# Two changes around the second attention: the place of the shift row in the queue, and a new second output projection

**Trace summary.** One profiled execution on the slowest core, in us unless ns is written; L12 is line 12 of the kernel. 1 busy time (PEld: TensorE's weight loads), 2 busy tenths in 40 slices (PEclk: granted clock), 3 DMA queues, 4 the chain that ended last, 5 costly groups with the idle time before them and its releaser, 6 DMA issues. The chain is left out here.

```text
span 3834.3 us, 64458 instructions
## 1 busy us (share of the span) xinstructions
PE 2977.1 (78%) x20107; PEld 1311.3 (34%) x20108; DVE 2419.3 (63%) x3442; ACT 1841.6 (48%) x2929; POOL 1435.8 (37%) x984
## 2 busy tenths in 40 slices
PE   3999999999999966699825999999669420838983
PEld 1333333333333326333321222222246320525661
DVE  5666666666666623788867899999543459334532
ACT  2555555555555520344533888889524430443331
POOL 0887787787787740100000010101036307520000
PEclk9999999999999987899956999999879755969955
DMA  2011111111111123200014222222111202130012
GB/s 78 28 43 50 38 43 50 38 43 50 38 43 50 38 94 122 52 1 0 1 54 108 56 47 55 55 48 55 50 51 45 65 30 92 47 93 16 8 38 66
DMA packets 264326, 189.82 MB, mean 50 GB/s; under 512 B 146165, under 2 KB 208494, under 8 KB 263400
## 3 DMA queue, kind: packets, MB, share of 16 engines
q1 hardware_dynamic: 255720, 172.58, 16.0%
q0 software_dynamic: 8512, 16.11, 1.3%
HBM read 102.26 MB, written 66.44 MB: 44 GB/s over the span
## 5 line engine op out<-in xcount | busy, mean ns | idle before, releaser
L312 POOL TENSOR_TENSOR attn_esum<-attn_esum,attn_prob 128x1024 f32<-128x1024 f32 x384 | 904.5, 2355 | 126.1 <-ACT attn_prob L463 105.2
L523 DVE TENSOR_REDUCE attn_half_max<-attn_peek 128x2 f32<-128x1024 f32 x512 | 627.0, 1225 | 439.0 <-PE attn_peek L350 439.0
L463 ACT ACTIVATE attn_prob<-attn_score 128x1024 f32<-128x1024 f32 x512 | 512.4, 1021 | 331.5 <-PE attn_score L333 330.8
L842 DVE TENSOR_REDUCE attn_half_max<-attn_peek 128x2 f32<-128x1024 f32 x512 | 588.1, 1218 | 51.4 <-PE attn_peek L761 51.2
L825 ACT ACTIVATE attn_prob<-attn_score 128x512 f32<-128x512 f32 x1024 | 556.1, 596 | 111.7 <-PE attn_score L775 99.1
L381 PE MATMUL attn_acc<-attn_prob,attn_v 128*64 128x512 f32 x2048 | 496.2, 605 | 0.1
L791 PE MATMUL attn_acc<-attn_prob,attn_v 128*32 128x256 f32 x4096 | 338.9, 404 | 9.1 <-ACT attn_out L817 7.6
L1616 POOL DMA_INDIRECT sorted_x<-attn_sent_rows,attn_send x64 | 62.5, 977 | 599.8 <-PE attn_score L775 564.3
L761 PE MATMUL attn_peek<-attn_ke,attn_qe 48*128 48x512 bf16 x1024 | 208.7, 404 | 44.2 <-DMA attn_ke<-k 32.0
L775 PE MATMUL attn_score<-attn_qe,attn_ke 49*128 49x512 bf16 x1024 | 206.7, 400 | 37.1 <-DMA attn_qe<-max 29.9
L350 PE MATMUL attn_peek<-attn_hi 64*128 64x512 f16 x1024 | 200.0, 387 | 44.8 <-DVE attn_half_max L523 44.8
(11 more groups left out here) (453 smaller groups left out, 4603.3 us busy)
## 6 DMA issues: line engine op xcount, KB each, us to landing
attn_xb<-attn_x_all SPq DMA_DIRECT2D x66, 256.0 KB, 2.5
attn_invB<-inv SPq DMA_DIRECT2D x64, 256.0 KB, 4.0
o<-attn_out SPq DMA_DIRECT2D x32, 512.0 KB, 2.6
out_o<-o SPq DMA_DIRECT2D x8, 2048.0 KB, 8.9
mix_f<-picked SPq DMA_DIRECT2D x16, 512.0 KB, 7.1
experts_x<-sorted_x SPq DMA_DIRECT2D x112, 65.0 KB
attn_qe<-q SPq DMA_DIRECT2D x192, 32.0 KB
attn_ke<-k SPq DMA_DIRECT2D x192, 32.0 KB
```

The source lines that it names most:

```text
L312: nc.gpsimd.tensor_tensor(own, before, prob[:, u % NPROB, :, :], ALU.add).then_inc(added, 1)
L463: nc.scalar.activation(prob[:, u % NPROB, :, :], score[:, u % 2, :, :], ACT.Exp).then_inc(exped, 1)
L523: V.tensor_reduce(half_max[:, half, :, t], peek[:], AX.X, ALU.max, negate=True).then_inc(maxed, 1)
L842: V.tensor_reduce(half_max[:, half, PAIR * pair:PAIR * (pair + 1), t], peek[:, m % NPEEK, :, :], AX.X, ALU.max, negate=True).then_inc(maxe ...
```

**Timings so far.**

| what | us |
|---|---|
| time, median of 3 | 3836.93 |
| the profiled execution, its own time / its span | 3835.93 / 3834.3 |
| attention of the second layer, first and last score matmul start | 2094.5, 2741.5 |
| projection "out1", first load issued / last bias addition starts | 2749.67 / 2810.25 |
| first load of the experts' stage issued | 2811.65 |
| a 256 KB broadcast load of inverses in the first attention (L250), issue to landing | 4.0 |
| the loads of "out1" (L923, L926), issue to landing, median | 2.9, 3.2 |
| mean granted TensorE clock, 2090 to 2747 / 2747 to 2811 | 0.95 / 0.50 |

**Computes.**

```python
def _L1_attn_ref(x, W_qkv, b_qkv, W_out, b_out):
    q, k, v = jnp.split(x @ W_qkv + b_qkv, 3, axis=2)   # each to (B, N, 16, 8)
    ...
    energy = jnp.einsum('bqhe,bkhe->bqhk', q, k)
    attn = jax.nn.softmax(energy, axis=-1) / sqrt(E)
    out = jnp.einsum('bihv,bvhd->bihd', attn, v)
    out = out.reshape(B, N, E)
    return out @ W_out + b_out
```

**Patch.** In the attention, the sums are stored as one row of each head (row 8 of its block) in a tensor of 16 rows; and in `body`, the shift row of half 1 is sent ahead of the stores of the previous item's half 1. The second output projection is a new function: it loads all sums at once as 128 x 512, inverts them once, stores them, and loads each chunk's inverses with every head's row spread over its 8 partitions; `o` and `inv` hold all tokens, and the accumulator has four buffers.

```diff
--- before.py
+++ after.py
@@ -693,11 +693,11 @@
             def store(i, half):
                 b, g = i // NG, i % NG
                 sp.wait_ge(read_out, NQ * i + half + 1)
-                for n, dst in enumerate((o_d, l_d)):
+                for first, count, dst in ((0, R, o_d), (R, 1, l_d)):
                     for h in range(HG):
-                        sp.dma_start(dst.rearrange("(g h r) t -> h g r t", h=HG, r=R)[
+                        sp.dma_start(dst.rearrange("(g h r) t -> h g r t", h=HG, r=count)[
                                          h, bass.ds(g, 1), :, bass.ds(b * SEQ + half * CH, CH)].rearrange("a r t -> (a r) t"),
-                                     out[h * COL + n * R:h * COL + (n + 1) * R, half, :]).then_inc(stored[half], DMA)
+                                     out[h * COL + first:h * COL + first + count, half, :]).then_inc(stored[half], DMA)
 
             def body(i, slot, first, final, aside):
                 if not final:
@@ -707,9 +707,9 @@
                     if not first:
                         sp.wait_ge(weighed, U * i)
                     load_v(i + 1, 1 - slot)
+                shift(i, slot, 1)
                 if not first:
                     store(i - 1, 1)
-                shift(i, slot, 1)
                 aside()
                 store(i, 0)
                 if not final:
@@ -972,6 +972,76 @@
                     ins = nc.vector.tensor_tensor(own, own, y[:, slot, :, :], ALU.add)
                 ins.then_inc(summed, 1)
             iterations(dve, body)
+
+
+def divided_projection(nc, name, o_d, sums_d, inv_d, scale, w, bias, s):
+
+
+    HEADS = sums_d.shape[0]
+    HD = P // HEADS
+    assert TOK == HD * CH
+    with Stage(nc, name) as st:
+        o, inv, sums = st.sb("o", [P, TOK]), st.sb("inv", [P, TOK]), st.sb("sums", [P, CH])
+        wt, bias_b = st.sb("wt", [P, D]), st.sb("bias_b", [P, D])
+        acc = st.ps("acc", [P, 4, TPC, D])
+        w_in, bias_in, sums_in, inv_out = (st.sem(n) for n in ("w_in", "bias_in", "sums_in", "inv_out"))
+        o_in, inv_in = ([st.sem(f"{n}{i}") for i in range(NCH)] for n in ("o_in", "inv_in"))
+        inverted, scaled, divided, projected, summed = (st.sem(n) for n in ("inverted", "scaled", "divided", "projected", "summed"))
+        block = st.block()
+
+        @block.sync
+        def _(sp):
+            pieces = lambda a: a.rearrange("h (n t) -> (h n) t", n=HD)
+            sp.dma_start(sums[:], pieces(sums_d)).then_inc(sums_in, DMA)
+            sp.dma_start(wt[:], w).then_inc(w_in, DMA)
+            sp.dma_start(bias_b[:], broadcast_rows(bias)).then_inc(bias_in, DMA)
+            for i in range(NCH // 2):
+                sp.dma_start(o[:, i * CH:(i + 1) * CH], o_d[:, i * CH:(i + 1) * CH]).then_inc(o_in[i], DMA)
+            sp.wait_ge(inverted, 1)
+            sp.dma_start(pieces(inv_d), sums[:]).then_inc(inv_out, DMA)
+            sp.wait_ge(inv_out, DMA)
+            for i in range(NCH):
+                own = slice(i * CH, (i + 1) * CH)
+                sp.dma_start(inv[:, own], inv_d[:, own].unsqueeze(1).to_broadcast([HEADS, HD, CH])).then_inc(inv_in[i], DMA)
+                if i >= NCH // 2:
+                    sp.dma_start(o[:, own], o_d[:, own]).then_inc(o_in[i], DMA)
+
+        @block.tensor
+        def _(pe):
+            pe.wait_ge(scaled, 1)
+            for i in range(NCH):
+                pe.wait_ge(divided, i + 1)
+                if i >= 4:
+                    pe.wait_ge(summed, i - 3)
+                for t in range(TPC):
+                    last = nc.tensor.matmul(acc[:, i % 4, t, :], o[:, i * CH + t * P:i * CH + (t + 1) * P], wt[:], start=True, stop=True)
+                last.then_inc(projected, 1)
+
+        @block.vector
+        def _(dve):
+            V = nc.vector
+
+            def divide(i):
+                dve.wait_ge(o_in[i], DMA)
+                dve.wait_ge(inv_in[i], DMA)
+                own = slice(i * CH, (i + 1) * CH)
+                V.tensor_tensor(o[:, own], o[:, own], inv[:, own], ALU.mult).then_inc(divided, 1)
+
+            def add_bias(i):
+                dve.wait_ge(projected, i + 1)
+                V.tensor_tensor(s[:, i * TPC:(i + 1) * TPC, :], acc[:, i % 4, :, :], bias_b[:].unsqueeze(1).to_broadcast([P, TPC, D]),
+                                ALU.add).then_inc(summed, 1)
+
+            dve.wait_ge(sums_in, DMA)
+            V.reciprocal(sums[:], sums[:]).then_inc(inverted, 1)
+            dve.wait_ge(w_in, DMA)
+            V.tensor_scalar(wt[:], wt[:], scale, None, ALU.mult).then_inc(scaled, 1)
+            dve.wait_ge(bias_in, DMA)
+            divide(0)
+            for i in range(NCH):
+                if i + 1 < NCH:
+                    divide(i + 1)
+                add_bias(i)
 
 
 def combine_stage(nc, name, ident, x, s, s_norm, f_d, f_turned, f_norm, x_out, xn_d, xnT):
@@ -2897,14 +2967,14 @@
 
 
         q1, k1 = scratch("q1", [3, P, TOK], BF16), scratch("k1", [3, P, TOK], BF16)
-        v1, o1, sums1 = scratch("v1", [4, TOK, 32]), scratch("o1", [P, TOK]), scratch("sums1", [P, TOK])
+        v1, o1, sums1 = scratch("v1", [4, TOK, 32]), scratch("o1", [P, TOK]), scratch("sums1", [16, TOK])
         dispatch(1, "top2", BLOCKS, "Wg bg")
         project_l1(nc, xnT, a["L1_attn_W_qkv"], a["L1_attn_b_qkv"], q1, k1, v1)
         with ExitStack() as held:
             weights = ExpertWeights(held, nc, "experts1", inputs("L1_ffn_", "W1 b1 W2 b2"))
             narrow_attention_stage(nc, ident, q1, k1, v1, o1, sums1, scratch("max1", [2, 2, 16, P], BF16),
                                    lambda st: RowScatter(st, s, send, pick_weight, sorted_x, weights, picked[1]))
-            output_projection(nc, "out1", o1, sums1, D ** -0.5, a["L1_attn_W_out"], a["L1_attn_b_out"], False, s)
+            divided_projection(nc, "out1", o1, sums1, scratch("inv1", [16, TOK]), D ** -0.5, a["L1_attn_W_out"], a["L1_attn_b_out"], s)
             sorted_experts(1, BLOCKS, weights)
         combine_stage(nc, "mix1", ident, x, s, None, picked[0], False, (a["L1_ffn_gamma"], a["L1_ffn_beta"], 1e-5), None, None, xnT)
```

**Effect.** The edit saved 1.7% of the run time.

| what | before | after |
|---|---|---|
| time, median (range), us | 3838.32 (3836.32 to 3841.73) | 3772.45 (3770.42 to 3774.28) |
| ratio, 95% interval | 1 | 0.9827 (0.981 to 0.9844) |
| profiled execution, time / span | 3835.93 / 3834.3 | 3773.14 / 3771.5 |
| attention, first score matmul to end of the last copy out of PSUM | 649.9 | 622.6 |
| projection, first load issued to first load of the experts' stage issued | 62.0 | 27.6 |

(The forecast started from 3836.93 us, the median of three runs of the kernel before; with a fourth it is 3838.32.) In the two traces the attention gives 27.2 us (2094.91 to 2744.77 before, 2097.32 to 2719.94 after) and the projection 34.4 us.

What follows compares the result with a forecast made beforehand. The prediction took TensorE's waits for the shift row to hold up the attention and the vector engine to pace the projection; gains of 40 and 28 us, together 68 us, gave 3769 us, range 3750 to 3795.

Steps and rivals of the forecast that it cites:

- 40 us in the attention: Attention: about 28 us of TensorE's waits for the shift row plus about 12 us of slow score matmuls behind them.
- 28 us in the projection: Projection: seven of eight inversions go, a head of about 13 us comes; stage ends near 2783 instead of 2811.
- The wait for the shift row: Attention, half 1: row sent about 3.2 us earlier, taking about 28 of 29.9 us of TensorE's waits.
- The slow steps behind these waits: Attention: score matmuls at 0.61 instead of 0.39 us after most waits; about 12 us comes back without the waits.
- The stores taken for free: Attention: the eight stores now behind the shift row are wanted by nobody for half an item; no cost given.
- The head of the projection: Projection start: sums in, one inversion, store, broadcast load, about 13 us without overlap; first matmul near 2764 instead of 2759.
- The pace of the chunks: Projection after its head: chunks follow at about 2.3 us, set by TensorE's four matmuls or the loads of 3 MB.

**Why the prediction was right in sum and wrong in its terms.**

The forecast was 3769 us, 68 us less, from 40 us in the attention and 28 us in the projection. Measured were 3772.45 us, 65.9 us less, and in the traces 27 us in the attention and 34 us in the projection. The sum came close by luck: the errors have opposite signs, in the attention even within one stage.

The main cause of the 65.9 us is double. The new projection alone made the kernel 36.3 us faster: seven of eight reciprocals of 3.34 us went, and TensorE's low clock behind them. Sending the shift row ahead of the stores alone made it 39.7 us faster: 28.7 us of TensorE's waits (29.9 to 1.2) and all the slow steps behind them went. With both, and a SyncE loop as short as before, the kernel was 75.2 us faster. The form of the stores in the changed kernel took a part of that back, by making the loop longer.

A step is one pair of score matmuls with the work around it, and a slow step is one at the low clock, up to 1.98 us instead of 1.11.

- **The wait for the shift row, right.** The prediction said that sending the row about 3.2 us earlier would take some 28 of TensorE's 29.9 us of waits. They fell to 0.4 us.
- **The slow steps behind these waits, too small, and right by luck.** The prediction put them at 12 us. TensorE's busy time in the attention, for the same 6100 matmuls, was 602.2 us before, 588.5 in the changed kernel, and 580.7 with the sums stored as 8 rows again and so a loop as short as before. So 21.5 us were to be had, and the term was little over half of it. The changed kernel's 13.7 us lie near 12 only because 10 of the 25 slow steps came back behind new waits.
- **The stores taken for free: the step that failed in the attention.** "The stores are wanted by nobody for half an item" is true, but the stores' own instructions were overlooked. The one-row stores need addresses of their own (224 register instructions instead of 112), SyncE's loop became 16 instructions longer, and at each of six back jumps the next item's loads were issued 1.7 to 2.0 us later. TensorE then waited 11.7 us for operands instead of 0.5, and the 10 slow steps that are left stand behind such waits. With the sums stored as 8 rows again the attention took 604.7 us instead of 622.6, and the whole kernel 3756.91 us.
- **Other waits, put at nothing.** TensorE also waited more for the copies out of its accumulator and for the maxima: 10.9 and 1.8 us from the attention's first score matmul on, against 7.6 and 0.5 before. So the attention's account is 29.5 us of waits for the row and 13.7 us of slow matmuls gained, 11.2 and 4.6 us of other waits lost, which makes 27.4; measured were 27.2. With the short loop it is 45.2 us, over the 40 of the forecast.
- **Cause of the loss at the back jumps, shown.** The loss follows where the loop's code lies. With 16 idle instructions put into the short loop, so that it lies where the changed kernel's does, the waits came back (11.3 us) and the kernel took 3775.63 us. With 32 idle instructions ahead of the changed kernel's loop, which moves it from 380..662 to 412..694 (positions of its first and last instruction in SyncE's compiled program), they vanished and it took 3756.71 us. In this set of runs the dear position cost 18.9 us. The packets of instruction queue 14 went the same way: 7 before, 38 after, 39 with the filler, 9 with the loop moved. That these packets are what SyncE waits for was not tested apart from the position; their times, in the gap at the jump, speak for it. The Trainium skill, "Runtime: NRT & Kernel Launch", section "Instruction fetch mechanics", says that a taken branch whose target lies outside the current window of two pages of 256 instructions forces a fetch before execution goes on. The four positions measured here (380..646, 384..658 and 412..694 free, 380..662 dear) agree with it, if a page begins at an instruction from 659 to 662 and another 256 before it. Where the pages begin was inferred from these runs, not read.
- **The head of the projection, right.** The prediction had one inversion, the round trip through HBM and the first broadcast load ahead of the first matmul, 14 us after the stage's first load is issued. It was 13.7 us (2724.43 to 2738.17).
- **The pace of the chunks: the step that failed in the projection.** The prediction let the chunks follow at about 2.3 us, with TensorE's four matmuls or the loads to set the pace. From the first matmul to the end of the last bias addition eight chunks took 13.0 us, 1.6 us each. The old stage ran at a granted clock of 0.50 (1.2 GHz), TensorE idle for some 5 us between chunks, and a chunk's matmuls took 2.07 us. In the new one the breaks are gone, the clock was 0.83 on average, and the matmuls took about 2.1 us in the first chunk (its bias addition starts at 2740.25) and 1.16 in the last ones. Then the vector engine sets the pace, with a multiplication and a bias addition of 0.69 us each a chunk: the last matmuls of a chunk are followed by a short wait for its product, 0.20 us at the last one. The loads of 3 MB kept up: the first broadcast was in use 3.8 us after its issue (2733.54 to 2737.33), the later ones and the loads among them landed 7.3 to 8.1 us after theirs, and the vector engine waited for them 6.7 us in the head and 0.9 us later. The pace is the most of the 6 us that the projection gave beyond the forecast.

Two cautions on sizes. The runs of the kernel before differ from set to set (medians 3832.12, 3838.32 and 3839.84 us), so a difference taken across sets is good to some microseconds: the whole change with a free loop was 75.2 us faster in one set and, with the loop moved, 83.1 us in another. And the price of the dear position is 18.9 us only where both kernels were run in one set; the traces say 17.9 us for the attention.

**What to carry to other kernels.**

A wait at the head of a step can be worth more than its length where TensorE's clock falls behind it (here 29.5 us of waits had 21.5 us of slow matmuls with them): count the slow matmuls behind all such waits and price them too. When a change adds instructions to a queue's loop, even register instructions at idle moments, compare the packets of the instruction queues before and after and the gap at the loop's back edge; if they grew, putting some instructions ahead of the loop, so that it moves, or sharing an address calculation between two tensors of one layout, can take the cost away, as both did here. And forecast a stage that becomes dense at the matmul time of a dense stage, not at that of the sparse stage it replaces, and then look which engine sets the pace.

**What the runs showed of the hardware that was not expected.**

- At a back jump of SyncE's loop of 282 instructions there were five instruction packets of 8 KB (39 in all in the attention, 0.32 MB) and a delay of 1.7 to 2.0 us, or nothing, depending on its position: from 380 to 662 it was dear, from 412 to 694 free. 266 and 274 instructions from 380 and 384 were free as well.
- A stall of 1.7 to 2.0 us on SyncE, an engine that idles for most of an item, became a stall of 1.7 to 2.0 us on TensorE about 12 us later (first load issued at 2212.80, TensorE's wait ended at 2224.57): the 24 loads behind it take 9.9 us to issue and were needed about when they landed.
- Waits of TensorE of 1.6 to 3.9 us for the shift row were followed by none to four steps at the low clock: 2.13 us by none at 2241.65 us and 1.98 us by four at 2321.36 us in the kernel before. What decides the number is left open.
